# The last layer's expert output moved behind the next step's third tile, and a row product padded to 128 rows

### What does this kernel compute?

```python
nx = _layer_norm(x, ln_gamma, ln_beta)
q = nx @ Wq
k = prototype_bank @ Wk
v = prototype_bank @ Wv
scores = jnp.einsum('bth,bph->btp', q, k) * H ** (-0.5)
weights = jax.nn.softmax(scores, axis=-1)
evidence = jnp.einsum('btp,bph->bth', weights, v)
combined = jnp.concatenate([nx, evidence, anchor], axis=-1)
router_probs = jax.nn.softmax(combined @ router_W + router_b, axis=-1)
h = jax.nn.silu(jnp.einsum('btc,ecr->bter', combined, e_w1) + e_b1)
expert_out = jnp.einsum('bter,erh->bteh', h, e_w2) + e_b2
routed = jnp.sum(expert_out * router_probs[..., None], axis=-2)
g = jax.nn.sigmoid(jax.nn.silu(combined @ gate_w1 + gate_b1) @ gate_w2 + gate_b2)
refined_delta = g * (routed @ out_w + out_b)
return x + refined_delta
```

### What was edited?

TensorE's output product and its wait, and VectorE's gating and stream update, leave `experts` and become `output`. For all pairs but the last, both engines call it inside the next step, at t == 2. The step then begins on TensorE after the third expert's weighting (`l_w`) and not after the stream update. Two waits keep the score maxima from overwriting banks 3 and 4 too early. Separately, the tiles of the shift's row product grow from 2 to 128 rows; all rows but the first two are zero, so the product has the same value.

```diff
--- before.py
+++ after.py
@@ -260,10 +260,10 @@
         with loop(engine, 1, B // 2 - 1) as i:
             step(i * 2, 0, True, True)
             experts(i + -1)
-            step(i * 2 + 1, 1, True, True)
+            step(i * 2 + 1, 1, True, True, i + -1)
         step(B - 2, 0, True, True)
         experts(B // 2 - 2)
-        step(B - 1, 1, True, False)
+        step(B - 1, 1, True, False, B // 2 - 2)
 
 
 def build(nc, xT, ctxN, ctxT, wmod, wmain, w3, outT, phases):
@@ -408,8 +408,8 @@
         QKS = [REST[:, r * N:(r + 1) * N] for r in range(2)]
         OBS = REST[:, 2 * N:3 * N]
         QKA = W[:, COLS["a0wq"][0]:COLS["a0wq"][0] + B * N]
-        ROW = [sb("ROW%d" % r, [2, N], bf16) for r in range(2)]
-        ONE2 = sb("ONE2", [2, 128], bf16)
+        ROW = [sb("ROW%d" % r, [128, N], bf16) for r in range(2)]
+        ONE2 = sb("ONE2", [128, 128], bf16)
         EA = sb("EA", [D, 7 * B], f32)
         EAP = sb("EAP", [D, 7, 2], f32)
         RA = sb("RA", [D, B * E3], f32)
@@ -628,8 +628,10 @@
                                                     w("ident"), start=True, stop=True)
                     last.then_inc(sem("l_pb"), 1)
 
-            def step(b, r, prev, ahead):
+            def step(b, r, prev, ahead, done=None):
                 kn, kT = CTX_N[r], CTX_T[r]
+                if done is not None:
+                    pe.wait_ge(sem("l_w"), at2("l_w", done, 3))
                 for t in range(len(CROSS_TILES) + 1):
                     if t == 0:
                         pe.wait_ge(sem("l_rowed"), at("l_rowed", b, 1))
@@ -648,7 +650,13 @@
                         pe.wait_ge(sem("l_probs"), at("l_probs", b, t))
                         nc.tensor.matmul(OB[:, 0:N], kn[0:kt, t - 1, :], P[v % 2][0:kt, 0:N], start=(t == 1),
                                          stop=(t == len(CROSS_TILES))).then_inc(sem("l_pv"), 1)
+                    if t == 2 and done is not None:
+                        output(done)
                     if ahead and t in ph.maxima:
+                        if done is not None and ph.maxima[t] == 0:
+                            pe.wait_ge(sem("l_tanh"), at2("l_tanh", done, 1))
+                        if done is not None and ph.maxima[t] == 1:
+                            pe.wait_ge(sem("l_delta"), at2("l_delta", done, 1))
                         maximum(b + 1, 1 - r, ph.maxima[t])
                     if prev:
                         tail(b - 1, 1 - r, t)
@@ -673,9 +681,11 @@
                     last.then_inc(sem("l_expert"), 1)
                 pe.wait_ge(sem("l_silu"), at2("l_silu", i, 7))
                 nc.tensor.matmul(bank[3][:, :], w3c("gw2"), HID[6], start=True, stop=True).then_inc(sem("l_g2"), 1)
+
+            def output(i):
+
                 pe.wait_ge(sem("l_routed"), at2("l_routed", i, 3))
                 nc.tensor.matmul(bank[4][:, :], w3c("ow"), XN[:, :], start=True, stop=True).then_inc(sem("l_out"), 1)
-                pe.wait_ge(sem("l_stream"), at2("l_stream", i, 1))
 
             with loop(pe, 0, B // 4) as q:
                 norms(q)
@@ -686,6 +696,7 @@
             for t in range(len(CROSS_TILES)):
                 tail(B - 1, 1, t)
             experts(B // 2 - 1)
+            output(B // 2 - 1)
 
         def last_scalar(act, ph):
             at, at2 = ph.c.at, ph.c2.at
@@ -705,7 +716,7 @@
                     one(at0, q * 2, "l_qf", "l_q", k + 1, XMS[k], bank[4 + k][:, :], ACT.Copy)
 
             def row(b, r):
-                one(at, b, "l_rowed", "l_rows", 1, ROW[r][:, :], MB[2][0:2, 0:N], ACT.Copy)
+                one(at, b, "l_rowed", "l_rows", 1, ROW[r][0:2, :], MB[2][0:2, 0:N], ACT.Copy)
 
             def tail(b, r, t):
                 half = slice(r * N, (r + 1) * N)
@@ -766,7 +777,11 @@
             nc.vector.tensor_tensor(RA[:, :].rearrange("p (b e) -> p b e", e=E3),
                                     bank[1][:, 0:B * E3].rearrange("p (b e) -> p b e", e=E3),
                                     w3c("rb").unsqueeze(1).to_broadcast([D, B, E3]), ALU.add)
-            nc.vector.memset(ONE2[:, :], 1.0)
+            for r in range(2):
+                nc.vector.memset(ROW[r][:, :], 0.0)
+            nc.vector.memset(ONE2[:, :], 0.0).then_inc(sem("l_cleared"), 1)
+            dve.wait_ge(sem("l_cleared"), 1)
+            nc.vector.memset(ONE2[0:2, :], 1.0)
             nc.vector.tensor_scalar(HGB[:, :], w3c("gb2"), 0.5, None, ALU.mult).then_inc(sem("l_anchored"), 1)
             dve.wait_ge(sem("l_anchored"), 1)
 
```

### What does the profiler show before the change?

The page is one execution under the profiler, slowest core; times in us unless marked ns, Lnnn a source line. Parts: engine busy times, 40 slices in busy tenths (PEclk is TensorE's granted clock), DMA queues, the critical chain, the costliest instruction groups (busy, mean ns, idle before and its releaser), DMA issues.

```text
span 6659.4 us, 147906 instructions
## 1 busy us (share of the span) xinstructions
PE 6053.3 (91%) x49714; PEld 3131.7 (47%) x49714; DVE 4120.8 (62%) x6520; ACT 4244.6 (64%) x8158; POOL 985.0 (15%) x1660
## 2 busy tenths in 40 slices
PE   6999999999777999999999677799999999979998
PEld 3444444444444444444444344344444444435554
DVE  5777767766555676666775355577776777634333
ACT  3777777777665777777776466477777777732222
POOL 3122112111111111111110011212211211100000
PEclk9999999999998999999999899899999999989998
DMA  2222222221112222322231011222223223111110
GB/s 86 76 66 59 71 71 60 65 77 43 54 57 78 69 64 66 78 72 70 59 75 34 25 58 58 60 76 66 59 71 77 60 59 78 34 33 42 43 46 22
DMA packets 180929, 402.17 MB, mean 60 GB/s; under 512 B 16992, under 2 KB 124560, under 8 KB 166416
## 3 DMA queue, kind: packets, MB, share of 16 engines
q1 hardware_dynamic: 180752, 400.01, 22.4%
HBM read 316.81 MB, written 83.14 MB: 60 GB/s over the span
## 4 chain that ended last, share of the span: by engine, by line
PE 73%; DVE 8%; issue 8%; ACT 7%; DMA 2%; SPq 1%; POOL 1%; ACTq 0%; DVEq 0%; POOLq 0%
PE bank L1062 18%; PE bank L1108 18%; PE pair L1078 14%; DVE MX L1404 3%; PE bank L1034 2%; ACT P L1238 2%; PE bank L649 2%; PE bank L1029 2%; PE bank L640 2%; DMA QP<-scr_q 2%; PE pair L1095 1%; PE pair L1084 1%; ACT QP L1249 1%; PE pair L578 1%; DVE ST L1361 1%
## 5 line engine op out<-in xcount | busy, mean ns | idle before, releaser
L1238 ACT ACTIVATE P<-bank 128x512 f32<-128x512 f32 (+1 forms) x5504 | 3103.6, 597 | 1350.2 <-PE bank L1062 1302.1
L1404 DVE TENSOR_REDUCE MX<-pair 128x2 f32<-128x802 f32 x3072 | 2922.7, 988 | 1297.6 <-PE pair L1078 1289.0
L1062 PE MATMUL bank<-QP,KP 128*128 128x256 bf16 (+1 forms) x11008 | 2089.9, 276 | 143.9 <-ACT P L1238 91.1
L1108 PE MATMUL bank<-P,VA 128*25 128x256 f32 (+1 forms) x22016 | 1755.6, 391 | 6.1 <-issue 0.7
L1078 PE MATMUL pair<-KP,QP 96*128 96x401 bf16 x6144 | 1574.6, 338 | 62.2 <-DMA QP<-scr_q 42.3
L1062 PEld LDWEIGHTS bank<-QP,KP 128*128 128x128 bf16 (+1 forms) x11008 | 857.5, 100 | 1578.2 <-ACT P L1238 915.1
L1108 PEld LDWEIGHTS bank<-P,VA 128*25 128x25 f32 (+1 forms) x22016 | 401.9, 102 | 711.2 <-issue 456.7
L1078 PEld LDWEIGHTS pair<-KP,QP 96*128 96x128 bf16 x6144 | 593.1, 98 | 182.2 <-DVE MX L1404 64.8
L1529 POOL COPY VA<-VN 128x416 f32<-128x416 f32 (+1 forms) x320 | 140.0, 438 | 2517.6 <-PE bank L1108 2436.4
L1408 DVE TENSOR_REDUCE MX<-pair 128x4 f32<-128x1024 f32 x256 | 311.1, 1222 | 324.5 <-PE pair L1084 324.0
L1249 ACT CAST QP<-pair 2x512 bf16<-2x512 f32 x640 | 339.4, 576 | 128.7 <-PE pair L1095 123.1
(11 more groups left out here) (213 smaller groups left out, 4597.8 us busy)
## 6 DMA issues: line engine op xcount, KB each, us to landing
KP<-scr_k SPq DMA_DIRECT2D x192, 900.6 KB
QP<-scr_q SPq DMA_DIRECT2D x960, 48.0 KB
CN<-ctx_n SPq DMA_DIRECT2D x40, 768.0 KB
scr_k<-KSF SPq DMA_DIRECT2D x48, 600.8 KB, 3.2
scr_k<-KSF SPq DMA_DIRECT2D x48, 600.0 KB, 3.2
CT<-ctx_t SPq DMA_DIRECT2D x24, 800.5 KB, 4.5
KP<-scr_ks SPq DMA_DIRECT2D x128, 144.0 KB
scr_q<-QS SPq DMA_DIRECT2D x80, 192.0 KB, 2.1
```

The source lines that it names most:

```text
L1062: last = nc.tensor.matmul(SC[half][0:kt, k * N:(k + 1) * N], KP[g][:, c0:c0 + kt], QP[g][:, h * N:(h + 1) * N], start=True, stop=True)
L1108: last = nc.tensor.matmul(OB[32 * h:32 * h + STEP + HD + 1, 0:N], VA[g % 2][0:kt, t, h, :], P[(g * ph.nt + t) % 2][0:kt, h * N:(h + 1) * N ...
L1238: nc.scalar.activation(P[v % 2][0:kt, half * 2 * N:(half + 1) * 2 * N], SC[half][0:kt, :], ACT.Exp, scale=SCALE).then_inc(sem("probs_full" ...
L1404: nc.vector.tensor_reduce(MX[:, r, c:c + 2], MP[j % 2][:, :].rearrange("p (t k) -> p t k", t=2)[:, :, 0:SPANS[0][1]], AX.X, ALU.max).then_ ...
```

### How long did it take before?

| | |
|---|---|
| time, median of 3 runs | 6666.6 us (6663.01 to 6669.19) |
| profiled execution | 6661.25 us, span 6659.4 us |
| PE busy over the span | 6053.3 us (91%) |
| DVE / ACT busy | 4120.8 us (62%) / 4244.6 us (64%) |
| mean granted TensorE clock | 0.972 of full speed |
| last layer's steps begin at about | 6001 us of the span |
| PE's wait for the stream update before a step | 12.6 us, 7 times, longest 1.8 us |
| PE's wait for the routed sum | 12.1 us, 8 times, longest 1.5 us |

### What was predicted before the run?

The prediction took TensorE to set the pace in the last layer, idle only at seven passages from experts to next step. 6666.6 - 17.7 (idle time) - 37 (clock) = 6612 us, range 6600 to 6645 us.

### Faster or slower?

New time over old: 0.9833, so faster.

| | before | after |
|---|---|---|
| median | 6664.8 us (4 runs) | 6551.3 us (4 runs, 6550.69 to 6555.03) |
| ratio, 95% interval | | 0.9833 [0.9816, 0.985] |
| span of the profiled execution | 6659.4 us | 6548.9 us |
| PE busy | 6053.3 us | 5960.6 us |
| mean granted TensorE clock | 0.972 | 0.978 |

Up to the last layer the two traces agree: its row products begin at 6001.2 us before and at 6000.8 us after. All of the gain lies behind that.

A forecast was written before the change was run, and what follows sets the result against it.

The forecast's parts named there:

- the part that it called worth nothing: Shift's row product, 2 to 128 rows: same 256 columns, same duration, no gain; clearing the new rows once under 1 us.
- Where TensorE waits between experts and step: Seven passages, last layer: waits of 1.51 and 1.82 us become about 0.8 us idle, saving 17.7 us.
- The clock stays up when the gap shrinks: Behind the experts in the last layer: the smaller gap leaves the clock up, saving 5.3 x 7 = 37 us.
- these two terms: Seven passages from experts to next step: 17.7 us of saved idle time and 37 us of clock.
- The clock's part: The 37 us from a clock staying up behind the experts, forecast from starting the next step behind the gate product.
- The two dangers that it named: Clock still falls behind experts: 6649 us; and also VectorE operations delay the step's exponentials 2.5 us each time: 6667 us.

### Why was the prediction wrong?

It put the gain at 55 us, all from the moved output product, and measured were 113 us. The main cause of the outcome is in the part that it called worth nothing: with the 128-row product alone, nothing moved, the kernel took 6577.5 us in place of 6665.5 us, 88 us less. With the move alone it took 6609.4 us, 56 us less. Both together give 114 us (6551.3 us), not 144: some 30 us are gained by either change and can be saved only once.

- **Where TensorE waits between experts and step: right.** The forecast was that the waits of 1.51 us for the routed sum and 1.82 us for the stream update would shrink to one of 0.8 us for the first exponential, 17.7 us saved in seven passages. With the move alone that wait was 0.67 us (0.84 once), and the waits fell from 23.2 us (12.6 us for the stream update and 7 x 1.51 us) to 4.9 us, 18 us saved. In the kernel after it is 1.06 us (1.23 once), as the two score tiles in front of it are 0.3 us shorter each; 15 us are saved there.
- **The clock stays up when the gap shrinks: right.** The granted clock was 0.50, the 1.2 GHz level, for 10.2 to 13.6 us behind each of the seven experts blocks that a step follows, and is 1.00 there after the change. The move alone shows it, with the old 2-row product, and its 56 us match the 55 us of these two terms.
- **"The row product streams the same 256 columns and stays as long, worth nothing by itself": the step that failed.** The first half is right: 0.28 and 0.27 us. The conclusion isn't, because it priced the product by its own duration and not by what it does to its neighbours. With 2 rows its weight load did not start before the products in front were through, and the following products were set back too; with 128 rows three distances between starts are about 0.1 us shorter each, and the tile takes 1.65 in place of 1.94 us. Times 208 this is 60 us. The prediction also took products that stand back to back for products at full pace; here they stood back to back and still came 0.3 us late in every tile. The trace of before held the hint: 81.0 us of idle time ahead of the 208 weight loads of this one product, and each load starting together with its product, where the load for the scores starts while the product in front runs.
- **What makes the neighbours wait is a bound between 64 and 65 rows, not the number 2.** With the move in place, 64 rows took 6603.9 us and 65 rows 6551.2 us, the time with 128. The weight load waits with 64 and starts 0.21 us early with 65. Tile by tile, 64 rows cost the same as 2 (202 of 207 distances between row products agree within 0.015 us) and 65 the same as 128 (203 of 207). The Trainium skill, TensorEngine Tiling (Array Packing), Key Properties, states that changing the tiling mode drains TensorE. The Trainium skill, TensorEngine Tiling (Array Packing), Available Configurations, lists tilings of 64 and of 32 rows beside the full 128. The traces agree with a drain: the weight load is late with 2 and 64 rows and early with 65 and 128. They don't show the mode itself. The Trainium skill, TensorE: Matmul & The Clock Gate, Why this matters for your kernels, says that a single product of 32 rows takes the time of one of 128; for the duration alone that agrees with 0.28 and 0.27 us, and here the duration was not the price.
- **The clock's part was not owned by the move alone: missed.** With the 128 rows alone the waits stay and the clock still falls in six passages of seven, but it is low for 34 us in all in place of 88. That is worth at most 27 us, half of the difference, and some 21 us by the distance from the first row product to the last (616.8 us before, 536.0 us with the 128 rows alone, of which 60 us are the tiles). The move takes the same low clock away at its root, so with both changes it is saved once. It is the larger part of the 30 us by which the single gains exceed the common one; some 3 us more are longer waits for exponentials, and the rest is not assigned.
- **The two dangers that it named did not come.** One was that the clock falls all the same (6649 us); it stayed at 1.00. The other was that VectorE's gate and stream update, now inside the step, delay its exponentials by 2.5 us each time; behind the 1.06 us wait TensorE waits for nothing more up to the step's first score maximum, which comes 7.62 us after the step's start where it took 12.58 us.

The accounts of the change as a whole: 15 us of waits, at most 41 us of clock (low clock from 5960 us to the end fell from 113 to 32 us, half of that) and 60 us of row products (0.29 us x 208) make 116 us; the spans differ by 110.5 us. The clock is too high by some 3 us: in six of the seven passages before, it fell 0.5 to 1.6 us ahead of the step's first product, 5.8 us in all, while TensorE was idle, and low clock costs nothing there. The other 2 to 3 us are not assigned.

Left open: why the clock returns sooner with the taller product. 64 rows without the move gave no time back (6659.9 us against 6662.2), 65 rows 76 us (6585.9 us), so the missing gaps explain most of it. How long the clock stays low also goes with the moment at which it falls, which no run set: with 64 rows it was low for 6.8 to 13.6 us in one execution. A share of the working rows, between 65 and 128 rows 8 us by the times, is neither shown nor excluded.

### What carries over to other kernels?

Price a small product by the distance from the start before it to the start after it, not by its duration. Look at its weight load: where that starts together with its own product, while others start early, a product of few rows between full ones may be costing its neighbours time. Idle time put down to "issue" is no sign alone, as the experts' weight loads have it too (52.2 us in all), and each of them starts together with the product in front of its own. If rows of zeros are free in memory, try it with more than 64 rows. Where TensorE waits twice in a row at a seam, count what the lower clock behind the seam costs as well as the waits: with the move alone it was some 38 us against 18 us.

### What did the runs show of the hardware that was not expected?

- A product of 65 rows, 63 of them zero, was cheaper by 53 us in 208 uses, 0.25 us each, than one of 64 rows; the product itself takes 0.28 us either way.
- Behind the same two waits of 1.51 and 1.82 us the low clock lasted 10 to 13.6 us where the step had 2-row products, and 0 to 6.9 us where it had 128-row ones. With 64 rows it was 6.8 to 13.6 us, with 65 rows 3.4 to 10.2 us.
- A single wait of 0.76 us between two steps was once followed by 6.9 us of low clock, in the kernel with the move alone; four others like it in that kernel were not. One of 1.06 us in the kernel after never was, in six passages.
